# Decoder layer on one core: softmax reciprocals turned by VectorE and spread over partitions by DMA

**Profiler page.** The page is one execution under the profiler, slowest core; times in us unless marked ns, Lnnn a source line. Parts: engine busy times, 40 slices in busy tenths (PEclk is TensorE's granted clock), DMA queues, the critical chain, the costliest instruction groups (busy, mean ns, idle before and its releaser), DMA issues.

```text
span 1128.8 us, 27198 instructions
## 1 busy us (share of the span) xinstructions
PE 1056.8 (94%) x8920; PEld 876.2 (78%) x8920; DVE 825.3 (73%) x3306; ACT 760.3 (67%) x2712; POOL 227.9 (20%) x294
## 2 busy tenths in 40 slices
PE   3479999999999999999999999999999999999983
PEld 2367788887878888887888888787888888787762
DVE  4545678778777878777777877877787787778483
ACT  3457767776766768676776777677677767667360
POOL 2030203131120313121130313113031311301111
PEclk9799999999999999999999999999999999999997
DMA  8761706225070703407060430607052250700000
GB/s 256 89 78 27 104 2 74 41 44 71 2 113 2 85 29 54 61 15 100 2 85 29 65 50 28 86 2 103 11 75 40 41 73 1 104 2 1 11 10 10
DMA packets 95482, 58.65 MB, mean 52 GB/s; under 512 B 5872, under 2 KB 94192, under 8 KB 95344
## 3 DMA queue, kind: packets, MB, share of 16 engines
q1 hardware_dynamic: 94912, 56.92, 33.5%
q10 hardware_dynamic: 432, 0.01, 0.0%
HBM read 40.13 MB, written 16.78 MB: 50 GB/s over the span
## 4 chain that ended last, share of the span: by engine, by line
PE 88%; DVE 6%; ACT 2%; DMA 1%; issue 1%; SPq 1%; POOL 0%; DVEq 0%; POOLq 0%; ACTq 0%
PE proj_bank L868 20%; PE probsT_bank L1002 15%; PE out_bank L1034 12%; PE proj_bank L876 10%; PE proj_bank L966 10%; PE score_bank L991 9%; PE proj_bank L922 4%; PE proj_bank L883 3%; PE score_bank L984 3%; DVE probsT L771 2%; DVE masked L733 1%; PE proj_bank L860 1%; DMA k_st<-parts_dram 1%; ACT probs L583 1%; SPq L400 0%
## 5 line engine op out<-in xcount | busy, mean ns | idle before, releaser
L583 ACT ACTIVATE probs<-masked,neg_max 128x128 f32<-128x128 f32 (+1 forms) x1024 | 457.3, 452 | 249.1 <-DVE neg_max L733 247.3
L771 DVE COPY probsT<-probsT_bank 128x384 f32<-128x384 f32 x512 | 259.7, 549 | 42.9 <-PE probsT_bank L1002 42.8
L733 DVE CUSTOM_DVE_ANT_0 masked<-score_bank,alibi 128x128 f32<-128x128 f32 (+1 forms) x512 | 154.9, 354 | 105.9 <-PE score_bank L991 97.4
L1002 PE MATMUL probsT_bank<-ident,probs 128*128 128x128 f32 x1536 | 218.7, 278 | 4.7 <-ACT probs L583 3.5
L733 DVE CUSTOM_DVE_ANT_0 masked<-score_bank,mask 128x128 f32<-128x128 f32 (+1 forms) x512 | 152.5, 355 | 73.2 <-PE score_bank L984 71.6
L1002 PEld LDWEIGHTS probsT_bank<-ident,probs 128*128 128x128 f32 x1536 | 174.0, 141 | 33.0 <-issue 16.2
L583 ACT ACTIVATION_READ_ACCUMULATOR probs<-masked,neg_max 128x1 f32 x1024 | 198.4, 194 | 0.0
L1034 PE MATMUL out_bank<-probsT,v 128*32 128x256 f32 (+3 forms) x2048 | 146.9, 334 | 9.0 <-DVE probsT L771 8.8
L1034 PEld LDWEIGHTS out_bank<-probsT,v 128*32 128x32 f32 (+1 forms) x2048 | 92.6, 124 | 66.8 <-DVE probsT L771 19.5
L436 POOL COPY recip<-recip_h 128x512 f32<-128x512 f32 x80 | 48.9, 611 | 403.3 <-DVE recip_h L752 394.9
L966 PE MATMUL proj_bank<-wo_s,y2T 128*128 128x256 f32 x512 | 120.2, 379 | 0.7 <-ACT recip L531 0.7
(11 more groups left out here) (111 smaller groups left out, 1944.8 us busy)
## 6 DMA issues: line engine op xcount, KB each, us to landing
parts_dram<-parts SPq DMA_DIRECT2D x32, 384.0 KB, 3.3
q_st<-parts_dram SPq DMA_DIRECT2D x96, 128.0 KB, 5.6
k_st<-parts_dram SPq DMA_DIRECT2D x96, 128.0 KB, 9.7
x_in<-in_x SPq DMA_DIRECT2D x16, 256.0 KB, 3.1
c_in<-in_ctx SPq DMA_DIRECT2D x16, 256.0 KB, 3.1
out<-y_out SPq DMA_DIRECT2D x16, 256.0 KB, 2.2
k<-in_wk SPq DMA_DIRECT2D x1, 1024.0 KB, 8.8
v<-in_wv SPq DMA_DIRECT2D x1, 1024.0 KB, 10.9
```

Of the source, the lines that this page charges most:

```text
L583: done = nc.scalar.activation(probs[:, t % HEAD_SLOTS, lo:hi], masked[:, t % 2, lo:hi], ACT.Exp, bias=neg_max[:, t % 2, q:q + 1], scale=-1 ...
L733: done = nc.vector.tensor_tensor_reduce(out=masked[:, t % 2, lo:hi], in0=score_bank[t % 2][:, lo:hi], in1=(mask1 if kind == 1 else alibi[: ...
L771: nc.vector.tensor_copy(probsT[:, copy_slot(t)], probsT_bank[t % 2][:, 0:SC]).then_inc(turned_copied, 1)
L1002: done = nc.tensor.transpose(probsT_bank[t % 2][:, c * P:(c + 1) * P], probs[:, t % HEAD_SLOTS, c * P:(c + 1) * P], ident[:])
```

**Old kernel.**

| what | value |
|---|---|
| time, median of 3 runs | 1130.96 us (1128.65 to 1131.32) |
| the profiled execution: time, span | 1130.64 us, 1128.8 us |
| PE busy | 1056.8 us (94%) |
| VectorE (DVE) busy | 825.3 us (73%) |
| ScalarE (ACT) busy | 760.3 us (67%) |
| GpSimd (POOL) busy | 227.9 us (20%) |
| granted TensorE clock, mean | 0.983 |
| chain that ended last | PE 88%, DVE 6%, ACT 2%, DMA 1%, issue 1% |

**Computes.**

```python
# for each of the two attentions, in float32
att = softmax(q @ k.T * scale + causal (+ alibi))   # 256 x 256 per head
y   = att @ v
x   = layernorm(x + y @ W_proj + b)
# then
x_q = round(x / x_scale); x = layernorm(x + (x_q @ wq.T) * x_scale * w_scale + bias)
```

**Change tried.** The five reciprocal units leave `UNITS`, and with them GpSimd's repetition, TensorE's four transposes and ScalarE's copy for each group. VectorE writes the reciprocals in another order and transposes them in 32x32 blocks into `recip_t`; SyncE stores that to DRAM in four transfers, and loads it again, broadcast over partitions, in two transfers (cross-attention) or eight (self-attention). VectorE divides at steps given by the new table `DIVIDED`. In SyncE's program these stores and loads are set between the other transfers, and the stacks' loads come apart: `q_st` after the load for the group that starts at step 16, `k_st` after that for step 20. Some units and norm steps move by one step, and `COPY_SLOTS` goes from 12 to 10.

```diff
 UNITS = [
-    (0, "q0", -1), (1, "q1", -1), (3, "m3", -2), (4, "k2", -1), (8, "o2", -2), (9, "xT", 1), (11, "q2", -1),
-    (12, "qq", 1), (13, "q3", -1), (14, "kk", 1), (15, "k3", -1), (16, "v2", -1), (17, "xqT", -2), (19, "n1", 0),
-    (19, "vv", 1), (20, "v3", -1), (21, "ffn", -2), (21, "ctxT", 0), (23, "o1", 0), (24, "m0", -1), (24, "k0", 0),
-    (25, "k1", 0), (27, "m1", -1), (27, "v0", 0), (28, "v1", 0), (29, "x1T", 0), (30, "m2", -1),
+    (0, "q0", -1), (1, "q1", -1), (3, "xT", 1), (4, "k2", -1), (9, "o2", -2), (11, "q2", -1), (12, "qq", 1),
+    (13, "q3", -1), (14, "kk", 1), (15, "k3", -1), (16, "v2", -1), (18, "xqT", -2), (19, "vv", 1), (20, "v3", -1),
+    (21, "ffn", -2), (21, "ctxT", 0), (23, "o1", 0), (24, "k0", 0), (25, "k1", 0), (27, "v0", 0), (28, "v1", 0),
+    (29, "x1T", 0),
 ]
-GROUP_TURNED = {"n1": 8, "m0": 16, "m1": 20, "m2": 24, "m3": -4}
+DIVIDED = {21: 8, 25: 16, 29: 20, 1: -8, 5: -4}
 EARLY = ("k2", "v2", "k3", "v3")
 EARLY_STEP = 26
 MIDDLE_STEPS = (14, 16)
-O2_STEPS = (5, 6, 7, 8)
+O2_STEPS = (6, 7, 8, 9)
 OUT_USES = 1 + H // 4
-HEAD_SLOTS, COPY_SLOTS = 4, 12
+HEAD_SLOTS, COPY_SLOTS = 4, 10
...
+def groups_done(i, first):
+
+    if first < 0:
+        i, first = i - 1, first + STEPS
+    return i + 1 if first < H else 4 * (i - 1) + (first - H) // 4 + 1
+
+
 def copy_slot(t):
-    t %= STEPS
-    return t % COPY_SLOTS if t < 24 else t % 8
+    return t % STEPS % COPY_SLOTS
...
+            def store_recip(i, first):
+
+                if not head_of(i, first):
+                    return
+                o, k, heads = out_parity(first), kind_of(first), group_heads(first)
+                sp.wait_ge(recip_turned, out_use(i, first)[0] + 1)
+                rows = recip_dram[o].rearrange("h (q b r) -> b (h q) r", q=QT, r=32)
+                for m in range(4):
+                    sp.dma_start(rows[m, 0:2 * heads], recip_t[32 * m:32 * m + 2 * heads, o]).then_inc(recip_stored[k], 16)
+
+            def spread_recip(i, first):
+
+                if not head_of(i, first):
+                    return
+                o, k, heads = out_parity(first), kind_of(first), group_heads(first)
+                sp.wait_ge(recip_stored[k], 64 * groups_done(i, first))
+                rows = recip_dram[o].rearrange("(a e) t -> a (e t)", e=2)
+                parts_of = P // (heads // 2)
+                for m in range(heads // 2):
+                    sp.dma_start(recip[m * parts_of:(m + 1) * parts_of, o], rows[m].partition_broadcast(parts_of)
+                                 ).then_inc(recip_loaded[k and 1 + o], 16)
+
+            def store_parts(i, n):
+
+                b = i + 1
+                wait_alone(sp, parts_ready, PARTS * b + 3 * n + 3)
+                if there(i):
+                    wait_alone(sp, stacks_loaded, 16 * SLOTS * 2 * b)
+                sp.dma_start(parts_dram[n].rearrange("l c p t -> p (l c) t"),
+                             parts[:, n].rearrange("p l c t -> p (l c) t")).then_inc(parts_stored[n], 16)
+
+            def load_stack(i, n):
+
+                b = i + 1
+                st, order = ((q_st, Q_PARTS), (k_st, K_PARTS))[n]
+                wait_alone(sp, parts_stored[n], 16 * b + 16)
+
+                if there(i):
+                    sp.wait_ge(scores_ready, head_of(i, H - 1)[3] + 1)
+                for s in range(SLOTS):
+                    sp.dma_start(
+                        st[s * D1:(s + 1) * D1],
+                        parts_dram[n, order[s]].rearrange("c (h d) t -> d (c h) t", d=D1),
+                    ).then_inc(stacks_loaded, 16)
+
             def body(i):
+                store_recip(i, -4)
                 if there(i + 1) and there(i):
                     wait_taken(sp, i, "xT", back=1)
@@ -382,29 +449,26 @@
                     if there(i - 1):
                         wait_taken(sp, i, "ctxT", back=1)
                     sp.dma_start(c_in[:], tiles(ctx_in[i])).then_inc(c_loaded, 16)
+                spread_recip(i, -4)
+                store_recip(i, 8)
+                spread_recip(i, 8)
                 if there(i + 1):
-
-                    b = i + 1
-                    for n in range(2):
-                        wait_alone(sp, parts_ready, PARTS * b + 3 * n + 3)
-                        if there(i):
-                            wait_alone(sp, stacks_loaded, 16 * SLOTS * 2 * b)
-                        sp.dma_start(parts_dram[n].rearrange("l c p t -> p (l c) t"),
-                                     parts[:, n].rearrange("p l c t -> p (l c) t")).then_inc(parts_stored[n], 16)
-                    for n, (st, order) in enumerate(((q_st, Q_PARTS), (k_st, K_PARTS))):
-                        wait_alone(sp, parts_stored[n], 16 * b + 16)
-
-                        if there(i):
-                            sp.wait_ge(scores_ready, head_of(i, H - 1)[3] + 1)
-                        for s in range(SLOTS):
-                            sp.dma_start(
-                                st[s * D1:(s + 1) * D1],
-                                parts_dram[n, order[s]].rearrange("c (h d) t -> d (c h) t", d=D1),
-                            ).then_inc(stacks_loaded, 16)
+                    store_parts(i, 0)
+                    store_parts(i, 1)
+                store_recip(i, 16)
+                spread_recip(i, 16)
+                if there(i + 1):
+                    load_stack(i, 0)
+                store_recip(i, 20)
+                spread_recip(i, 20)
+                if there(i + 1):
+                    load_stack(i, 1)
                 if there(i - 2):
                     sp.wait_ge(ln_steps[2], LN_VECTOR * (i - 2) + LN_VECTOR)
                     sp.dma_start(tiles(out[i - 2]), y_out[:]).then_inc(out_stored, 16)
+                store_recip(i, 24)
+                spread_recip(i, 24)
...
-            def spread(i, first):
-
-                heads = 16 if first % STEPS < H else 4
-                use, _, _ = out_use(i, first)
-                o = out_parity(first)
-                wait_alone(pool, recip_h_ready, use + 1)
-                if not isinstance(use, int) or use > 1:
-                    wait_alone(pool, out_taken, use if heads == 16 else use - 1)
-                nc.gpsimd.tensor_copy(
-                    recip[:, o].rearrange("p (a d) -> p a d", a=2 * heads),
-                    recip_h[:, o, 0:2 * heads].unsqueeze(2).to_broadcast([P, 2 * heads, H * H // heads]),
-                ).then_inc(recip_ready, 1)
-
...
-                elif what in GROUP_TURNED:
-                    act.wait_ge(full, before + 1)
-                    nc.scalar.copy(recip[:, out_parity(GROUP_TURNED[what])], pb[:]).then_inc(taken, 1)
...
+                o = out_parity(first)
                 wait_alone(dve, probs_ready, n + size)
                 of = sums[:, kind - 1, h:h + size]
                 if kind == 1:
-                    dst = recip_h[:, out_parity(first), 2 * h:2 * (h + size)]
-                    done = nc.vector.reciprocal(dst.rearrange("p (q j e) -> p q j e", q=QT, e=2),
-                                                of.rearrange("p (e j) q -> p q j e", e=2))
+                    dst = recip_h[:, o].rearrange("p (j e g q) -> p g e j q", e=2, g=2, q=QT)[:, h // 8]
+                    done = nc.vector.reciprocal(dst, of.rearrange("p (e j) q -> p e j q", e=2))
                 else:
-                    dst = recip_h[:, out_parity(first), 0:2 * size]
-                    done = nc.vector.reciprocal(dst.rearrange("p (j q e) -> p j q e", q=QT, e=2),
-                                                of.rearrange("p (j e) q -> p j q e", e=2))
+                    dst = recip_h[:, o, 0:2 * size].rearrange("p (e j q) -> p e j q", e=2, q=QT)
+                    done = nc.vector.reciprocal(dst, of.rearrange("p (j e) q -> p e j q", e=2))
                 if last:
                     done.then_inc(recip_h_ready, 1)
-
-            def divide_values(i, what):
-
-                first = GROUP_TURNED[what]
-                o = out_parity(first)
-                wait_taken(dve, i, what)
+                    dve.wait_ge(recip_h_ready, use + 1)
+                    nc.vector.transpose(recip_t[:, o], recip_h[:, o]).then_inc(recip_turned, 1)
+
+            def divide_values(i, first):
+
+                o, k = out_parity(first), kind_of(first)
+                size = 16 if k == 0 else 4
+                rounds = groups_done(i, first) if k == 0 else (groups_done(i, first) + 1) // 2
+                dve.wait_ge(recip_loaded[k and 1 + o], 16 * size // 2 * rounds)
+                dve.wait_ge(pv_done, head_of(i, group_of(first)[1] - 1)[3] + 1)
                 p = (first % STEPS - H) // 2
-                dst = y1T[:] if what == "n1" else y2T[:, p:p + 2]
+                dst = y1T[:] if k == 0 else y2T[:, p:p + 2]
                 halves = [a.rearrange("p (k t) -> p k t", k=2) for a in (out_bank[o][:], recip[:, o])]
                 nc.vector.tensor_tensor(dst, *halves, ALU.mult).then_inc(out_taken, 1)
...
-                    for what in units_at(i, t - 1):
```

(49 more changed lines are left out.)

**Effect.** New time over old: 1.0317, so slower.

The kernel after takes 1164.61 us, the median of 4 runs (1160.37 to 1176.44), against 1131.14 us before: a ratio of 1.0317, 95% interval 1.0235 to 1.0399. It was forecast at 1088 us. The profiled execution took 1160.37 us, with a span of 1158.5 us.

A forecast was written before the change was run, and what follows sets the result against it. The prediction took TensorE, busy 94% of the span, as the bound. From 1131 us it took 50 for the transposes and added 8 for new waits and the tail, giving 1089; it predicted 1088 us, range 1074 to 1106.

The forecast's parts named there:

- the trip is hidden and `k_st` lands near step 30: Reciprocals' DRAM trip, 5 to 6 us, hidden in five steps' 10 us; k_st, needed at step 32, lands near step 30.
- the way to a slower time: SyncE's ordered queue delays broadcasts or k_st: 4 us lost in each of 16 bodies, about 1145 us; chance of slower 0.05.
- 50 us for the transposes: In TensorE's program, removing 320 transposes takes away 50.3 us of busy time, counted as 50 us off the kernel's time.
- shortens the time almost one for one: TensorE, busy 94% of the span: work taken from its program should shorten the time almost one for one.
- new waits in steps without a unit: Steps 30, 31, 5 and 10 leave TensorE only its share of a head while ScalarE needs 1.3 us: 6 us added.
- the 2 us set aside: In the tail, where nothing hides the longer trip through DRAM, 2 us added.

**Why the prediction was wrong.**

The change takes five reciprocal units of four transposes each out of every body of TensorE's program, and sends the reciprocals through DRAM instead. The prediction said 1088 us; the kernel went from 1131 to 1164.6 us.

**The main cause: the loads of the stacks `q_st` and `k_st` now leave late, between the reciprocals' small transfers, and each delays the other from step 16 to 32.** Before, `k_st` left 24.1 us ahead of its first use; in the kernel after it waits in SyncE's program for the trip of the group of step 20, and leaves 8.7 us ahead. A store of a cross-attention group's turned reciprocals is 4 KB, and the two stacks are 1.5 MB a body. With the reloads of the two stacks left out, and all else as in the kernel after, the kernel took 1118.05 us: 46.6 us less, and below the 1131 us of before. The waits agree: TensorE's on `k_st` fell from 47.6 to 12.8 us, VectorE's on the broadcasts from 33.0 to 17.9 us. In the kernel after a store took 4.1 us to the next issue of SyncE with `q_st` still in flight and 6.0 us behind `k_st` and an output store of 256 KB; without the reloads it was 2.2 us.

**The step that failed: the trip is hidden and `k_st` lands near step 30.** The prediction priced the trip of the reciprocals through DRAM at 5 to 6 us from 256 KB transfers taken alone, `k_st` at 6 us from its issue, and the time from step 24 to 32 at 2.0 us a step, 16 us. In a body in the middle `k_st` left 5.3 us after the store of the group of step 20 began, as priced, though that trip's broadcast had yet to land. But `k_st` was used only 8.7 us after its first issue (554.12 to 562.83 us): six issues take 3.0 us of SyncE before the last one starts to travel. And TensorE stood ready for it at 561.62 us, 12.8 us after that store began at 548.85, not 16. Steps 24 to 32 took 17.1 us before the change (9.81 and 7.33), and with three units gone from them and no waits they take 15.0 (8.70 and 6.30): the change itself brought the deadline nearer. And the next trips, for the groups of steps 24 and 28, run under `k_st`; the prediction had them at the unloaded price. It named this queue as the way to a slower time, at 1145 us, but gave a slower time a chance of 0.05.

**A second step that failed: 50 us for the transposes.** The prediction took the busy time of their row, 50.3 us, as what TensorE gets back. But matmuls overlap, and the next one starts before a transpose ends:

```profile
592.50 0.60 PE L922 MATMUL proj_bank<-ident,recip 128*128 128x128 f32 x4
592.86 0.47 PE L876 MATMUL proj_bank<-wv_h,cT_h 128*128 128x512 f32 x1
```

This unit lasted 0.60 us, but the next matmul began 0.36 us after the unit's start. From the start of each unit to the start of the matmul behind it, all 80 of them together come to 34.6 us. A body in the middle shows nearly the same. With the stack reloads left out and the quantisation moved behind the copies, it took 62.66 us instead of 64.93, and TensorE was busy for 62.30 us of it instead of 64.56:

```profile
553.48:618.41 64.93, 64.56 (x557) 54.10 (x557) 50.14 (x205) 46.86 (x171) 14.10 (x18) 1.00 0.33 50
...
544.95:607.61 62.66, 62.30 (x537) 51.84 (x537) 51.88 (x212) 44.21 (x166) 11.42 (x13) 1.00 0.16 48
```

(The first is of the kernel before; us, then PE, PEld, DVE, ACT, POOL busy, PEclk, DMA share, GB/s.) That is 2.3 us a body, some 36 us over 16 bodies.

**Neither of the two orders tried in one queue serves.** With `k_st` put ahead of the trip for the group of step 20, the kernel took 1200.4 us: `k_st` was on time, but the reciprocals' store took 10.7 us, and VectorE's wait on the y2T broadcasts (those of the cross-attention groups) rose from 24.1 to 75.8 us. With the stack loads started by ScalarE on its own queue it took 1139.1 us. So 25.6 of the 46.6 us go when the loads leave SyncE's program. The other 21.0 stay: the loads still travel beside the small store, whose next issue came 8.0 us after its first, and ScalarE spends some 5 us a body on starting them. How the 21.0 divide between these two was not measured.

**Not seen: the step by which the norm and the quantisation moved.** The reciprocals come later, so `o2` starts a step later, and with it all up to the quantisation, which came to stand on VectorE right in front of the copies that TensorE's product with v for the 8-head group needs. One of its two instructions also ran beside a GpSimd addition and took 1.37 us instead of 0.43. The stretch from step 16 to 20 grew from 8.08 to 9.23 us, though a unit had left it. With the quantisation moved behind the copies and the stack reloads left out the kernel took 1102.7 us, 15.3 us less than with the reloads left out alone; the slow instruction still took 1.27 us there, so it is the place that was gained. Moved alone, with the reloads in place, it gained nothing (1171.9 us): the wait for `k_st` went from 47.6 to 71.2 us. With the loads on ScalarE's queue the same edit gained 6.1 us (1139.1 to 1133.0). While transfers decide when step 32 begins, time won in the steps ahead of it is waited away. The Trainium skill, in "GPSIMD Engine Reference", section "Specifications", has GpSimd's SBUF interfaces shared with VectorE; the traces agree: with that addition beside it the instruction took 1.37 to 1.39 us, in the last two bodies of the kernel before as well, and with GpSimd idle 0.43 us, in two late bodies of the kernel after as well.

**A price on top: the clock.** Behind a wait of 4.3 us for `k_st` the granted clock fell to half. Windows of the kernel after (us; then PE, PEld, DVE, ACT, POOL busy, PEclk, DMA share, GB/s):

```profile
215.00:224.00 9.00, 8.57 (x65) 6.17 (x63) 7.90 (x29) 5.82 (x23) 0.55 (x1) 1.00 0.66 95
224.00:228.00 4.00, 0.12 (x2) 0.16 (x3) 0.57 (x2) 0.39 (x2) 0.00 (x0) 0.87 0.92 116
228.00:231.00 3.00, 3.00 (x16) 2.93 (x15) 1.53 (x10) 0.99 (x4) 0.00 (x0) 0.50 0.14 46
231.00:234.00 3.00, 3.00 (x17) 3.00 (x16) 1.81 (x3) 1.71 (x6) 0.00 (x0) 0.54 0.27 69
234.00:245.00 11.00, 11.00 (x89) 9.68 (x88) 8.01 (x35) 7.74 (x29) 0.00 (x0) 1.00 0.21 68
```

TensorE stood nearly still from 224 to 228 us, ran some 6 us at 1.2 GHz, and was back at 2.4 GHz after 234. Matmuls of the same kind took 410 ns there:

```profile
227.88 0.80 PE L1026 MATMUL score_bank<-k_st,q_st 96*128 96x128 bf16 x4 [4.30 <-DMA k_st<-parts_dram]
...
228.69 0.41 PE L916 MATMUL proj_bank<-x1T_l,wq_h 128*128 128x256 f32 x1
```

against 279 ns on average before. The mean clock went from 0.983 to 0.971. It is a small part of why TensorE's busy time fell by 24.3 us and not by 50.3: without the reloads, and so without these waits, it fell by 29.7 us (1056.8 to 1027.1). The larger part is the overlap told above.

**What was right.** TensorE does bound the kernel where nothing else waits, and what leaves its program shortens the time almost one for one: in the body above the time fell by 2.27 us and TensorE's busy time by 2.26. From step 24 to 28, two units less gave 9.81 to 8.70 us even in the kernel after. The 6 us that the prediction set aside for new waits in steps without a unit were not needed in that body: TensorE's idle time was 0.37 us before and 0.36 without the two obstacles. The ends cost more than the 2 us set aside. In the run without the obstacles the prologue is longer by 6.8 us, which the prediction had at nothing: VectorE waits 8.6 us for its first broadcast, where it waited 4.4 us for ScalarE's copy, and TensorE 14.6 us for the first `k_st`, where it waited 12.4. The tail is longer by 3.0 us. With 36 us for the transposes the sum is 1128.8 - 36 + 9.8 = 1102.6 us, against a span of 1102.8.

**What to carry to other kernels.**

Taking work off the engine that bounds a kernel pays only as long as what replaces it stays out of sight, so price a small transfer as it lands beside the bulk transfers of the same stretch, not alone, and add the issuing queue's own time: here the store of 4 KB took 2.2 us to the next issue in a quiet queue and 4 to 11 us near the loads of the stacks, on either queue. Take the worth of a removed group of matmuls from start to start of what follows, not from its busy time: 34.6 us here, not 50.3. When a shift of a few steps comes with a change, look at what it places in front of the copies that the bounding engine waits for. And if an edit that must help does not, ask which other chain sets the time of that stretch; clear that first and try it again.

**What the runs showed that was not expected.**

- A second queue does not protect a small transfer: with the stack loads on ScalarE's queue, the reciprocals' store still kept SyncE waiting for 6.6 us, and the kernel stayed 21.0 us above the one without reloads.
- After a wait of 4.3 us on one stack load the clock was granted at half for some 6 us (410 ns for a matmul of 279). An estimate from these 6 us: the work of 3 us was done in them, so the wait cost about 3 us more.
- VectorE's quantising instruction took 1.37 us while GpSimd ran an addition of 128x512 numbers, and 0.43 us while GpSimd stood still, in the kernel before and in the kernel after.
- The 320 transposes with 50.3 us of busy time took only 34.6 us of TensorE's program from start to start, since the matmul behind each group of four began before the last of them had ended.
